# One subtraction moved into a select tree, and the readout matmuls issued one step earlier

### Which function is being tuned?

```python
# attention: scores of the normed rows against the context, softmax, readout
attn = softmax(where(mask, layernorm(x) @ ctx.T * scale, -1e30))
x = x + tanh(g_xattn) * (attn @ ctx)
# spline layer: signs of the normed rows give scores, the best tile of 64 is picked
xn = layernorm(layernorm(x)) * gamma + beta
cluster_scores = sign(xn) @ cluster_sigs.T
tile_scores = sign(xn) @ tile_sigs.T
tile_idx = argmax(where(in_best_cluster, tile_scores, -inf))
x_slice = take_along_axis(xn, DIMS[tile_idx])   # 16 of 1024 columns
# ... min and max per tile, spline of the 16 columns, scatter into zeros
x = x + tanh(g_ffn) * out
```

### Which lines change?

The subtraction `low_probs` no longer follows the tree. It is made inside it, behind the two predicated copies of the first level (and where a step has no tree, in its old place). On TensorE, readout 0 is issued ahead of the rounds, and round c then issues readout c+1 ahead of the turn c, so readout 1 comes ahead of turn 0, and the readout that stood between key 6 and the last turn of X is gone from there. No instruction is added or removed. In the last step of the readouts all eight are issued together, as before.

```diff
                     for n in range(2 * R):
                         readout(st, n)
+                else:
+                    readout(st, 0)
                 for c in range(NC - 1):
                     if not last_at(st, 1):
-                        readout(st, c)
+                        readout(st, c + 1)
                     turn_h(st, c)
                     if c > 0:
                         key(st, c - 1)
...
                 turn_x(st, 0, -1)
                 turn_h(st, NC - 1)
                 key(st, NC - 2)
-                if not last_at(st, 1):
-                    readout(st, NC - 1)
                 turn_x(st, 1, -1)
                 key(st, NC - 1)
...
                             ready[h] = chain.local
+                        if n == 0:
+                            low_probs(st)
                     chain.wait()
                     nc.vector.tensor_copy(XS[:, :, :], rows[:, :, D - DS:D]).then_inc(gathered, 1)
...
-                low_probs(st)
+                if not st.on(3):
+                    low_probs(st)
                 if not last_at(st, 2):
                     last_row(st)
                 x_stats(st, 0)
```

### What did one profiled run look like?

One profiled execution on the slowest core, in us unless ns is written; L12 is line 12 of the kernel. 1 busy time (PEld: TensorE's weight loads), 2 busy tenths in 40 slices (PEclk: granted clock), 3 DMA queues, 4 the chain that ended last, 5 costly groups with the idle time before them and its releaser, 6 DMA issues.

```text
span 648.7 us, 10801 instructions
## 1 busy us (share of the span) xinstructions
PE 476.4 (73%) x3574; PEld 382.5 (59%) x3576; DVE 515.5 (79%) x1196; ACT 359.1 (55%) x675; POOL 420.5 (65%) x469
## 2 busy tenths in 40 slices
PE   2998989797979798887979797979745735467000
PEld 2987778686869586867777686858633512122000
DVE  4259898988899898989798979898898687999300
ACT  2557678494958485766668585948363711223000
POOL 2307566768577776768586858696758940477774
PEclk9999899897989897989799888989777856688555
DMA  8604345162524343434344342612303210000000
GB/s 300 204 1 163 130 164 225 82 236 122 212 107 189 129 164 131 163 130 163 131 162 162 131 170 124 252 72 100 126 5 131 83 48 1 3 6 6 7 7 4
DMA packets 19769, 76.96 MB, mean 119 GB/s; under 512 B 6256, under 2 KB 7424, under 8 KB 17664
## 3 DMA queue, kind: packets, MB, share of 16 engines
q1 hardware_dynamic: 17376, 75.73, 30.0%
q0 software_dynamic: 2048, 0.53, 0.4%
q10 hardware_dynamic: 288, 0.00, 0.0%
HBM read 42.17 MB, written 34.08 MB: 118 GB/s over the span
## 4 chain that ended last, share of the span: by engine, by line
PE 34%; DVE 23%; issue 23%; POOL 17%; ACT 1%; DMA 1%; POOLq 0%; ACTq 0%; DVEq 0%
POOL out_dram L629 10%; PE PS L895 10%; PE PS L945 5%; PE PS L947 4%; PE PS L946 4%; DVE WV L1265 4%; DVE XH L1318 3%; POOL XH L589 3%; PE PS L882 2%; PE PS L924 2%; PE PS L861 2%; PE PS L913 2%; DVE X L1239 2%; DVE MSQ L1254 1%; DVE MX L1202 1%
## 5 line engine op out<-in xcount | busy, mean ns | idle before, releaser
L666 ACT ACTIVATE SG<-PS,GB 128x512 f16<-128x512 f32 x128 | 98.8, 778 | 84.4 <-PE PS L895 83.3
L882 PE MATMUL PS<-CT,XT 128*128 128x128 f32 x1024 | 135.1, 278 | 0.1
L882 PEld LDWEIGHTS PS<-CT,XT 128*128 128x128 f32 x1024 | 123.9, 192 | 4.1 <-issue 3.8
L1239 DVE SCALAR_TENSOR_TENSOR X<-PS,COEF,X 128x512 f32<-128x512 f32 x128 | 93.1, 740 | 36.1 <-PE PS L947 36.0
L895 PE MATMUL PS<-IDENT,XH 128*128 128x128 f32 x480 | 87.7, 315 | 27.9 <-POOL XH L589 27.9
L895 PEld LDWEIGHTS PS<-IDENT,XH 128*128 128x128 f32 x480 | 68.8, 164 | 51.0 <-issue 38.4
L1318 DVE COPY_PREDICATED XH<-KBITS,XH 128x1024 f32<-128x1024 int32 (+3 forms) x180 | 94.8, 584 | 1.2 <-DVE XH L1318 0.4
L945 PE MATMUL PS<-CTXH,PTH 128*128 128x512 f32 x128 | 67.3, 526 | 34.6 <-DVE PTL L1221 30.8
L629 POOL DMA_INDIRECT out_dram<-X,IDX x64 | 64.6, 1009 | 40.6 <-DVE X L1502 21.4
L1333 DVE BATCH_NORM_STATS2 ST<-X 128x6 f32<-128x512 f32 x128 | 81.6, 681 | 4.2 <-DMA X<-in_x_dram 4.2
L612 POOL TENSOR_SCALAR X<-X,YA,YC 128x1024 f32<-128x1024 f32 x64 | 79.6, 1261 | 4.8 <-POOL YC L603 4.8
(11 more groups left out here) (173 smaller groups left out, 927.3 us busy)
## 6 DMA issues: line engine op xcount, KB each, us to landing
X<-in_x_dram SPq DMA_DIRECT2D x16, 2048.0 KB, 9.7
out_dram<-X SPq DMA_DIRECT2D x64, 512.0 KB, 2.9
CTX<-in_ctx_dram SPq DMA_DIRECT2D x16, 512.0 KB, 3.8
out_dram<-X,IDX POOLq DMA_INDIRECT x64, 2.1
SLOPE<-L_ffn_spline_slopes_dram SPq DMA_DIRECT2D x1, 64.0 KB, 4.7
XN<-_L_ffn_spline_bases_dram SPq DMA_DIRECT2D x1, 64.0 KB, 2.3
XN<-L_ffn_spline_slopes_dram SPq DMA_DIRECT2D x1, 64.0 KB, 2.3
G<-in_g_xattn_dram ACTq DMA_DIRECT2D x1, 0.5 KB, 2.9
```

The lines of the kernel that those rows point to most:

```text
L666: nc.scalar.activation(out, source, function, **more).then_inc(bank_free, 1)
L882: mm = nc.tensor.matmul(keys[:, i, :], XT[:, c % 4, i * P:(i + 1) * P], CT[:, c, :], start=False, stop=(c == NC - 1 and i == R - 1))
L1239: nc.vector.scalar_tensor_tensor(X1[:, k, i, cols], OB[n % 2], COEF[:, i:i + 1], X[:, k, i, cols], ALU.mult, ALU.add, accum_out=OSUM[:, i, ...
```

### How fast was the old version?

| what | value |
| --- | --- |
| time, median of 3 | 653.25 us (652.72 to 660.5) |
| profiled execution, its time and span | 650.44 us, span 648.7 us |
| granted TensorE clock, mean | 0.865 |
| TensorE matmul busy | 476.4 us (73%), 3574 instructions |
| VectorE busy | 515.5 us (79%) |
| ScalarE busy | 359.1 us (55%) |
| GpSimd busy | 420.5 us (65%) |
| chain that ended last | PE 34%, DVE 23%, issue 23%, POOL 17% |

### What happened to the run time?

New time over old: 1.065, so slower.

The changed kernel takes 697.55 us (median; 695.78 to 698.83), the kernel before 653.14 us in the same comparison: a ratio of 1.065, with a 95% interval of 1.057 to 1.073. The change costs 44 us.

The account below looks back on a forecast made before the run. Bound by a loop of VectorE's tree, normed rows and TensorE's rounds up to the last keys; +0.7 +1.2 to 1.9 -0.7 -1.0 -1.0, less about 0.2, near -0.3 us a step, -4 us over 15 steps: 649 us, range 639 to 661.

Parts of the forecast that it names:

- a step 0.3 us shorter: Sum over one steady step: between -0.8 and -0.1 us, less about 0.2 us for colliding rows norms; near -0.3 us.
- turn 0 starts no earlier: Front of the step: readouts 0 and 1 fill TensorE's waits, but the 0.68 us subtraction delays the normed rows.
- readout 2 would wait for the first add: TensorE behind turn 0: a new wait, since the first add ends at 311.33 us whatever TensorE does.
- The 0.7 us to be gained as the subtraction no longer stands ahead of the first add: VectorE behind the tree: -0.7 us a step, as the subtraction is gone ahead of the first add.
- The price of that wait: TensorE at readout 2: displaced turn 1 and key 0 cost 1.2 us at full clock to 1.9 at half.
- The 1.0 us to be gained between the last keys and the next tree: End of the step: VectorE, held by the last readout's add, is free earlier; the 1.0 us gap goes.
- The 1.0 us to be gained as GpSimd's chain starts a round earlier: End of the step: some 1.0 us less of the 2.36 us statistic beside GpSimd's context subtraction.
- The way to the other side: Long statistic does not shrink, half clock lasts through the add's wait: about 1.0 us more a step, 668 us.
- Late rows: Rival in the experiments, no chance given: the subtraction in the tree delays the normed rows, and that is the loss.

### Why was the prediction wrong?

The prediction had a step 0.3 us shorter; it became 3.35 us longer, in the mean of the steady steps.

The main cause: the change puts readout 2, which needs VectorE's first add, directly behind turn 0, so in the step looked at TensorE is idle for 2.33 us before turn 0 and for 2.41 us after its 0.63 us of work. Its granted clock falls to half and is back at full 8 us after readout 2 has begun. The loop that sets a step runs from GpSimd's first small operation, which waits for the statistics behind readout 5's add, through GpSimd's context split to the tree's end, and from there to readout 2 and readout 5. From readout 2 to readout 5 the same matmuls, with only the two short ones that start the keys added, take 8.00 us instead of 5.14 in the mean. With both waits filled by matmuls of no use, order and wait otherwise unchanged, the clock stays full, this stretch takes 4.79 us, and the kernel takes 661.26 us instead of 697.55, 36 us less; the kernel before, its waits filled likewise, gains only 14 us (640.34 against 654.5). So of the 44 us of the loss, 21 remain where both have the full clock in the steady steps, and 22 to 23 are the clock. With VectorE's slices moved behind the second add, so that readout 2 waits no longer, the changed kernel takes 652.31 us, and all of the loss has gone; what that edit would give the kernel before was not measured.

Point by point:

- **The prediction that turn 0 starts no earlier, since the rows bound it: right.** From the tree's end to turn 0 it was 4.03 us before and 4.33 after, in the mean of the steady steps. The 0.68 us subtraction in the tree cost its full length: the loop's part from GpSimd's first small operation of a step to the tree's end went from 14.37 to 15.01 us, and with the subtraction moved alone the kernel took 664.73 us, a ratio of 1.016.
- **That readout 2 would wait for the first add: right, and well placed.** TensorE waited 2.41 us there. Readout 2 itself starts no later after the tree than before (7.37 against 7.53 us).
- **The 0.7 us to be gained as the subtraction no longer stands ahead of the first add: 0.16 us came.** The add itself began 6.57 us behind the tree's end against 6.20 us before. VectorE's last row, which needs the factors that GpSimd makes behind its power, began later too (1.16 against 0.98 us). In the two steps in which the power took 1.94 us the row began at 0.35 us and the add at 5.75 us; in the five in which it took 3.4 us, at 1.3 to 1.5 us and 6.7 to 6.9 us.
- **The price of that wait, 1.2 us at full clock to 1.9 us at half, for turn 1 and key 0 that now stand behind readout 2: the step that failed.** It took half clock for turn 1 and key 0 alone. The lower clock covered all of TensorE's work from readout 2 to the turn behind readout 4. In the kernel before, TensorE began its run with turn 0, readout 1, turn 1 and key 0 while VectorE was still on its way to the first add, so part of the half clock fell on work that nobody waited for; there it lasted 4.9 us a step in the mean, in the changed kernel 10.2 us. The measured term is +2.86 us a step, where the prediction's price less the round that it took off again leaves 0.2 to 0.9 us; with TensorE's waits filled in both kernels it is 0.45 us (4.34 to 4.79).
- **The 1.0 us to be gained between the last keys and the next tree: off the path.** The prediction ran the loop up to the last keys; it leaves them at readout 5, through GpSimd. The gap did close, but the tree is held further on, at a small statistic that lasts until GpSimd's context subtraction ends. The Trainium skill, page "SBUF — State Buffer", section "Who interferes with whom", has GpSimd's only pair of ports shared with VectorE's second pair: where a VectorE instruction in a mode that uses both pairs meets one of GpSimd, the one issued first holds the shared pair for its whole length and the other is blocked. The trace agrees with such a hold, though it does not show the mode: in the kernel before the statistic took 2.36 us from 297.85 us while GpSimd's subtraction ran from 296.90 to 300.18 us, and 0.16 us at 86.63 us, where the subtraction had ended at 84.22 us. In the kernel before, with only the last readout a round earlier, the gap was closed too, and a step was 30.67 us against 30.75 (by the medians, 650.72 against 656.17 us, some 0.4 us a step less at most, an estimate).
- **The 1.0 us to be gained as GpSimd's chain starts a round earlier: it did not come.** The chain hangs on the statistics behind readout 5's add. One round less stands ahead of readout 5, but turn 1 and key 0 now stand behind readout 2, which starts when the add lets it: with the waits of both kernels filled and the clock full the two nearly cancel, and readout 5 comes 0.45 us later behind readout 2, not earlier. At the clock that the changed kernel had, it comes 2.86 us later. The long statistic took 2.34 us, as good as before.
- **The way to the other side, named at 668 us: the right mechanism at a third of its weight.** It had the half clock last through the wait for the first add, at 1.0 us a step; the loss was 3.35 us a step. The prediction gave "slower by over 2%" a chance of 0.09.
- **Late rows were not it.** With the slices moved behind the second add turn 0 came as late behind the tree's end as in the changed kernel (4.50 against 4.33 us), and it took 652.31 us. Nor was ScalarE: with its sums of squares taken over an eighth of the columns the changed kernel took 696.1 us.

The two kernels with filled waits, at full clock, show what makes up the other 21 us: 1.49 us a step, of which 0.64 us is the subtraction, 0.40 us is the later start of readout 2 (7.35 us behind the tree's end against 6.95, as the first add began at 6.55 us against 6.14) and 0.45 us is from there to readout 5.

The Trainium skill, page "TensorE: Matmul & The Clock Gate", section "Part 1: The HAM clock gate", has the clock set by how busy the engine has recently been. The runs here agree: over the steady steps of the changed kernel the granted clock was 0.85 with the two waits and 1.00 with them filled. The Trainium skill, page "PSUM — Partial Sum Buffer", section "Engine vs sequencer instructions", says that matmuls start and complete in program order. The trace agrees: turn 1 needs the same rows as turn 0, which ran at 332.52 us, and it stood behind readout 2's wait until 337.00 us.

### What carries over to other kernels?

On an engine that works in order, an instruction moved ahead must not only be ready itself at that point; what it is put in front of is work that may have been filling the wait. Price a new wait on TensorE by the granted clock of everything that follows it on the loop, not only by its idle time, and look for idle stretches with little work between them: two of them, 2.33 and 2.41 us with 0.63 us of work between, stood ahead of the half clock here. No run filled only one of them. Before crediting a gap that closes, follow the loop through every engine: here it ran through the sixth readout's statistics and GpSimd, and the last keys were not on it.

### What did the runs show of the hardware?

- Matmuls of no use in TensorE's waits made the kernel before faster, 640.34 us against 654.5 us, with 26 matmuls a step more.
- The stretch at half clock was not of one length. In the kernel before, the granted clock was 0.57 from 308.3 to 316.15 us in one step, with TensorE busy for 7.81 of the 7.85 us, and 0.54 for only 3.6 us (278.5 to 282.1 us, 3.58 us busy) in the step ahead of it. In the changed kernel it was 0.50 from 335.5 to 343.5 us, 7.94 of 8.00 us busy. Where readout 2 to readout 5 ran at full clock (4.34 to 4.35 us, 7 of 12 steady steps) a step of the kernel before lasted 29.8 to 30.9 us; where it took 5.9 to 6.4 us, 31.0 to 31.9 us.
- GpSimd's power on 128x8 elements (L576) took between 1.64 and 3.46 us for the same shape, most often 1.94 or 3.43 us. The median was 1.94 us before and 3.19 us after. No run here tells what decides it.
